# Attention on eight cores: values and sums leave PSUM by one ScalarE copy, and score banks are handed over two heads at a time

**Profile.** The page is one execution under the profiler, slowest core; times in us unless marked ns, Lnnn a source line. Parts: engine busy times, 40 slices in busy tenths (PEclk is TensorE's granted clock), DMA queues, the critical chain, the costliest instruction groups (busy, mean ns, idle before and its releaser), DMA issues. The chain is left out here.

```text
span 724.9 us, 8668 instructions; the slowest of 8 cores (718.0 to 724.9 us)
## 1 busy us (share of the span) xinstructions
PE 616.2 (85%) x3312; PEld 480.7 (66%) x3312; DVE 511.4 (71%) x867; ACT 423.4 (58%) x435; POOL 96.3 (13%) x88
## 2 busy tenths in 40 slices
PE   1597999999999999806896399989879589999998
PEld 1375777777788788605675265545447489998886
DVE  5989999999959997135369587786725656554542
ACT  5689998999699995014488444444442134443431
POOL 0000000000000000035454133334340000000000
PEclk9998999999999999956899558777899789999999
DMA  8943545454786544175300301010007045445541
GB/s 251 324 146 145 199 149 188 161 203 152 219 272 195 197 177 183 50 233 167 100 12 11 116 7 53 11 50 30 30 1 212 25 156 169 163 159 178 189 156 58
DMA packets 31561, 99.57 MB, mean 137 GB/s; under 512 B 4224, under 2 KB 5376, under 8 KB 31168
## 3 DMA queue, kind: packets, MB, share of 16 engines
q1 hardware_dynamic: 31136, 98.50, 40.7%
q0 software_dynamic: 384, 0.52, 0.3%
HBM read 72.79 MB, written 26.21 MB: 137 GB/s over the span
## 5 line engine op out<-in xcount | busy, mean ns | idle before, releaser
L319 ACT ACTIVATE f_wf<-f_wf 128x2048 f32<-128x2048 f32 (+1 forms) x144 | 244.6, 1764 | 13.1 <-DVE f_wf L435 12.1
L569 PE MATMUL f_ps<-f_xt,f_hilo 128*128 128x512 f32 x528 | 126.3, 396 | 4.2 <-DVE f_hilo L458 4.2
L600 PE MATMUL f_ps<-f_hilo,f_ht 128*128 128x512 f32 x528 | 120.9, 389 | 1.3 <-DVE f_hilo L458 1.3
L569 PEld LDWEIGHTS f_ps<-f_xt,f_hilo 128*128 128x128 f32 x528 | 100.8, 191 | 28.4 <-DVE f_hilo L458 4.6
L600 PEld LDWEIGHTS f_ps<-f_hilo,f_ht 128*128 128x128 f32 x528 | 99.0, 188 | 22.8 <-DVE f_hilo L458 1.7
L762 DVE TENSOR_TENSOR f_hilo<-f_wf,f_hilo 128x1024 fp32r<-128x1024 f32 x44 | 53.9, 1225 | 40.1 <-ACT f_hilo L851 40.0
L851 ACT ACTIVATE f_hilo<-f_wf 128x1024 fp32r<-128x1024 f32 x44 | 46.4, 1054 | 38.1 <-PE f_ps L927 31.7
L902 PE MATMUL f_ps<-f_xt,f_hilo 128*128 128x256 f32 x528 | 66.8, 283 | 0.0
L902 PEld LDWEIGHTS f_ps<-f_xt,f_hilo 128*128 128x128 f32 x528 | 64.8, 192 | 0.1
L1393 ACT ACTIVATE at_prob<-at_pst 128x512 f32<-128x512 f32 (+1 forms) x64 | 34.1, 543 | 52.5 <-PE at_pst L1547 37.4
L927 PE MATMUL f_ps<-f_hilo,f_ht 128*128 128x512 f32 x264 | 62.4, 395 | 0.0
(11 more groups left out here) (170 smaller groups left out, 822.5 us busy)
## 6 DMA issues: line engine op xcount, KB each, us to landing
f_wf<-codes SPq DMA_DIRECT2D x44, 512.0 KB, 5.1
weights<-f_wf SPq DMA_DIRECT2D x44, 512.0 KB, 2.7
f_wf<-weights SPq DMA_DIRECT2D x44, 512.0 KB, 3.7
qk_wnat<-w_qkv SPq DMA_DIRECT2D x12, 512.0 KB, 5.1
at_wnat<-w_o SPq DMA_DIRECT2D x8, 512.0 KB, 3.4
f_under_h<-x SPq DMA_DIRECT2D x4, 512.0 KB, 9.8
f_under_x<-x SPq DMA_DIRECT2D x1, 2048.0 KB, 13.4
x<-f_under_x SPq DMA_DIRECT2D x8, 256.0 KB, 3.2
```

The source lines that it names most:

```text
L319: act.activation(chunk(i), chunk(i), ACT.Prelu, scale=scale, bias=bias, alpha=alpha).then_inc(s_chain, 1)
L569: pe.matmul(out, w[wi][:, k, :], xt[:, xi, k, :], start=(k == 0 and wi == 0 and xi == 0), stop=False)
L600: ins = pe.matmul(out, ht[:, hi, j, t * P:(t + 1) * P], w[wi][:, jj, :], start=(j == 0 and hi == 0 and wi == 0), stop=False)
```

**Starting point.**

| what | value |
| --- | --- |
| time, median of 3 runs | 729.8 us (729.71 to 733.32) |
| the profiled execution's own time | 726.65 us |
| its span (slowest core, core 6) | 724.9 us |
| TensorE matmul busy | 616.2 us, 85% |
| VectorE busy | 511.4 us, 71% |
| ScalarE busy | 423.4 us, 58% |
| GpSimd busy | 96.3 us, 13% |
| mean granted TensorE clock, by core | 0.900 to 0.912 |

**Task.**

```python
x = L0_attn_hidden_states                      # (4, 512, 1024)
x = x + 0.5 * ffn(layernorm(x))                # NF4 weights with low-rank terms, 1024 -> 2752 -> 1024
x = x + attn(layernorm(x))
x = x + 0.5 * ffn(layernorm(x))

# attn: 32 heads of 32, 8 key/value heads (4 heads share one), rope on q and k
scores = jnp.einsum('bhqd,bhkd->bhqk', q, k) / math.sqrt(HEAD_DIM)
masked = jnp.where(causal, scores, NEG)
chunk_max = masked.reshape(b, N_HEADS, s, n_chunks, 16).max(axis=-1)
_, topk_idx = jax.lax.top_k(chunk_max, 8)      # 8 of 32 chunks for each query and head
allowed = causal & (tok_mask | init_mask | recent_mask)   # chosen chunks, first 128 keys, last 128 keys
attn = jax.nn.softmax(jnp.where(allowed, scores, NEG), axis=-1)
out = jnp.einsum('bhqk,bhkd->bhqd', attn, v)   # then out @ wo.T
```

**Change tried.** There are two parts. In the first, one ScalarE activation copies the whole bank `po` (128 x 512) to a tile `raw` in SBUF once the values and sums of a group are complete; VectorE takes the reciprocal and the product from `raw`; and TensorE waits for that copy, no longer for the product, before it writes `po` again. The copy of group G-1 stands at the end of ScalarE's step G, that of the last group before the last two `o_hi`. In the second part, TensorE signals the scores after heads 0 and 1 and again after heads 2 and 3, VectorE reduces each half on its own, and TensorE overwrites each half of `psc` as soon as that half of the reduction before has been signalled.

```diff
-        inv = m_.sb("inv", [P, 2, OWN])
+        raw = m_.sb("raw", [P, 2 * OWN])
...
+            def copy(G):
+                act.wait_ge(s_pv, G + 1)
+
+                after(act, s_o, G)
+                act.activation(raw[:], po[:, 0:2 * OWN], ACT.Copy).then_inc(s_raw, 1)
...
                     if kind == TURN and at == [0] and G >= 2:
                         o_hi(G - 2)
+                if G >= 1:
+                    copy(G - 1)
+            copy(N - 1)
             for G in range(N - 2, N):
                 o_hi(G)
...
-                dve.wait_ge(s_sc, turn + 1)
-                dve.tensor_reduce(cm[:, :, 0:nc_t], psc[:, :, 0:keys].rearrange("p h (c k) -> p h c k", k=CHUNK),
-                                  AX.X, ALU.max).then_inc(s_cm, 1)
+                for two in range(2):
+                    heads = slice(2 * two, 2 * two + 2)
+                    dve.wait_ge(s_sc, 2 * turn + two + 1)
+                    dve.tensor_reduce(cm[:, heads, 0:nc_t], psc[:, heads, 0:keys].rearrange("p h (c k) -> p h c k", k=CHUNK),
+                                      AX.X, ALU.max).then_inc(s_cm, 1)
 
                 after(dve, s_pa, turn - OT + 1)
-                dve.wait_ge(s_cm, turn + 1)
+                dve.wait_ge(s_cm, 2 * turn + 2)
...
             def divide(G):
-                dve.wait_ge(s_pv, G + 1)
+                dve.wait_ge(s_raw, G + 1)
+                dve.reciprocal(raw[:, OWN:2 * OWN], raw[:, OWN:2 * OWN]).then_inc(s_inv, 1)
+                dve.wait_ge(s_inv, G + 1)
 
                 after(dve, s_ol, G - 1)
-                dve.reciprocal(inv[:, G % 2, :], po[:, OWN:2 * OWN]).then_inc(s_inv, 1)
-                dve.wait_ge(s_inv, G + 1)
-                dve.tensor_tensor(o[:, G % 2, :], po[:, 0:OWN], inv[:, G % 2, :], ALU.mult).then_inc(s_o, 1)
+                dve.tensor_tensor(o[:, G % 2, :], raw[:, 0:OWN], raw[:, OWN:2 * OWN], ALU.mult).then_inc(s_o, 1)
...
-                after(pe, s_cm, nth(G, t))
                 for h in range(GROUP):
+                    if h % 2 == 0:
+                        after(pe, s_cm, 2 * nth(G, t) - 1 + h // 2 if nth(G, t) else 0)
                     pe.matmul(psc[:, h, 0:keys], qa[0:96, G, h, t * P:(t + 1) * P], ka[0:96, G, 0:keys],
                               start=True, stop=False)
 
                     ins = pe.matmul(psc[:, h, keys - P:keys], identb[:], laterb[:], start=False, stop=True)
-                ins.then_inc(s_sc, 1)
+                    if h % 2 == 1:
+                        ins.then_inc(s_sc, 1)
...
-                    after(pe, s_o, G)
+                    after(pe, s_raw, G)
...
-                            pe.wait_ge(s_cm, OT * N)
+                            pe.wait_ge(s_cm, 2 * OT * N)
```

More of the change, by code:

```diff
@@ L1302, in attend @@
         s_st, s_p, s_dg = m_.sem("scores_t"), m_.sem("prob"), m_.sem("diagonal")
+        s_raw = m_.sem("values_copied")
         s_pv, s_inv, s_o = m_.sem("values"), m_.sem("inverse_sums"), m_.sem("divided")
```

**Estimate beforehand.** It took TensorE, busy most of the attention stage and sometimes idle for VectorE, as the bound; 8.9 - 0.8 + 1 - 3.5 + 1.5, about 7 us, gave 722.8 us, between 715.5 and 729 us.

**After the run.** Run time went down by 2.5%.

| | before | after |
| --- | --- | --- |
| time, median of 4 runs each on the same chip | 730.52 us | 712.42 us (711.75 to 713.01) |
| ratio, with its 95% interval | | 0.9753 (0.972 to 0.9786) |
| the profiled execution's own time | 726.65 us | 711.75 us |
| its span (slowest core) | 724.9 us | 710.0 us |

The kernel became faster by 18.1 us; the interval says 15.6 to 20.5 us. The two profiled executions lie 14.9 us apart. From here on, "stretch of the values" is the time from the start of a core's first value matmul to the start of its last. The spans of the 8 cores fell by 14.7 us in the mean (721.2 to 706.6 us). Of this, 14.2 us lie in that stretch (108.1 to 93.9 us) and 1.1 us in the part of the attention stage ahead of it; what follows, projection and second feed-forward, shrank by 0.5 us, and the attention stage began 1.2 us later.

A forecast was written before the change was run, and what follows sets the result against it.

The forecast's parts named there:

- The wait for the value bank: Attention stage: 8.9 us of TensorE's waiting to overwrite the value bank goes, except about 0.8 us before the last group's values.
- The give-back at the penalties: Attention stage: with VectorE busy 14.19 of 16 us, TensorE partly waits for penalties instead; 3 to 4 us given back.
- The halves: Attention stage: earlier start of halved reductions gains 1 us where VectorE waits for scores; they add 0.1 us per call.
- The clock: Attention stage: fewer idle gaps may hold TensorE's granted clock up, worth 1 to 3 us, entered as 1.5.
- The way to the other side: Attention stage: VectorE is the limit; copy and extra reductions cost 8 us, making 738 us, or 734; slower has chance 0.05.

**Why the forecast of 722.8 us was right in its direction and missed in its size.**

The kernel was forecast at 722.8 us (715.5 to 729 us) and took 712.42 us, below that range, against 730.52 us before: a ratio of 0.9753 (0.972 to 0.9786).

**The main cause.** TensorE no longer waits for VectorE's product before it writes the value bank again; it waits for ScalarE's copy of 0.59 us. With the whole change in place and only this wait put back to the product, the kernel took 731.69 us, as much as the kernel before; the wait is then 12.5 us, against 9.0 us before. The copy without the halves took 718.28 us, the halves without the copy 727.91 us. Of the 14.2 us that the stretch of the values became shorter (108.1 to 93.9 us, mean of 8 cores), 6.5 us are idle time of TensorE (13.8 to 7.3 us), and 7.7 us are the same matmuls run faster (94.3 to 86.6 us busy), as the granted clock rose from 0.80 to 0.88. Some of the latter is lost ahead of the stretch, where the clock fell from 0.56 to 0.51 and TensorE's busy time rose by 2.1 us; over the whole program it fell by 5.3 us.

**The wait for the value bank.** The forecast let 8.9 us of waiting fall to 0.8 us. That was right: it went from 9.0 to 0.8 us in the mean of the cores, and the 0.8 us stands where it was forecast, ahead of the last group's values.

**The give-back at the penalties.** The forecast gave 3 to 4 us back, because TensorE would then wait for VectorE's penalties. That was right for the copy alone, where this wait grew from 4.6 to 8.8 us. With the halves, with which VectorE starts on the first two heads while TensorE still computes the others, it is 6.0 us. The forecast read the wait from VectorE being busy for 14.19 of 16 us, but 2.29 of these are one operation of 64 columns that takes 0.19 us as a rule. In the stretch of the values of all 8 cores, each of the 18 waits for the penalties before the change, and each of the 26 after it, ends within 2 us after a short VectorE operation that was drawn out in this way, until a write of GpSimd had ended (the last section has the rows). So these traces point to such collisions rather than to a full VectorE; no run tests this.

**The halves.** They were put at 1 us. Alone they make no difference that the interval bears out (0.9971, 0.9925 to 1.0016). On top of the copy the profiled executions show 3.0 us in the stretch of the values (96.9 to 93.9 us) and 1.4 us ahead of it (31.1 to 29.7 us). So by the traces this term was too small by some 3 us. Alone, the halves shortened the same two parts by 2.0 and 1.6 us, so it is not shown that they are worth more once the copy is there. The measured times put the step from the copy alone to the whole change at 5.9 us, but with overlapping intervals.

**The clock: the step that failed.** It was in the sum as the least certain term, 1 to 3 us, entered as 1.5 us. It was worth 7.7 us in the stretch of the values, more than the idle time itself. Idle and give-back terms together came to 8.9 - 0.8 + 1 - 3.5 = 5.6 us against 6.5 us measured, so nearly all of the miss that the traces show is this term. The rows to size it stood in the profile before. On core 6 two neighbouring stretches had granted clocks of 0.54 and 0.99 (near 1.2 and near 2.4 GHz), and the same eight value matmuls took 1.08 us in the one and 0.64 us in the other:

```profile
486.38 1.08 PE L1559 MATMUL at_po<-at_prob,qkv_va 128*32 128x256 f32 x8
...
503.41 0.64 PE L1559 MATMUL at_po<-at_prob,qkv_va 128*32 128x256 f32 x8
```

At a mean clock of 0.80, 40% of the stretch was at the lower level (0.6 x 1.00 + 0.4 x 0.50 = 0.80), 43 of 108 us. TensorE was busy for 87% of the stretch (94.3 of 108.1 us), and the value matmuls take 41% less time at the higher level, so by an estimate up to 15 us were to be had. How much of that would come was not to be read from the profile before. At 0.88 the lower level has 24% of 93.9 us, 23 us: 20 us less, which by the same estimate is 7 us, beside the 7.7 us measured.

That the gaps set the clock is shown by three runs, not only read from the two traces. With 12 small matmuls put into the gap of the kernel before, the clock rose to 0.85 and the kernel became faster, 725.32 us (0.9906 to 0.9977), though it did more. With the same matmuls where TensorE does not wait, the clock was 0.81 and the kernel slower, 731.97 us (1.0026 to 1.0072). With them in the gap that the change had left, the clock rose from 0.88 to 0.93 and the time stayed at 712.02 us in spite of 72 more matmuls.

The Trainium skill, "TensorE: Matmul & The Clock Gate", Part 1, says of TensorE: "the default state is throttled, and activity releases the throttle." The traces agree: before the change, on core 2, the granted clock was 0.50 from 400 to 420 us, where TensorE was busy for 15.0 of 20 us, and 1.00 from 200 to 300 us, where it was busy throughout.

**The way to the other side** that the forecast named was that VectorE is the real limit and the longer hand-over costs 8 us. It did not come: the extra reductions did cost 0.2 us per group (32.3 to 33.7 us for all of them, core 2), and VectorE's busy time in the whole program rose from 512.3 to 515.8 us in the mean of the cores, but this did not set the time. Although VectorE now waits for the copy, its waits on core 2 from 420 to 520 us came to 14.5 us against 16.8 us before.

**What stays open.** The traces account for 14.9 us between the slowest cores, the medians differ by 18.1 us; the part between was not traced. Timed again beside the experiments, the kernel before took 728.67 and 728.21 us, so the true gain may be some 2 us smaller than 18.1 us, which still leaves it more than twice the 7 us forecast. How the clock would fare with no gap at all was not tried, as the wait for the penalties is left in every kernel.

**What to carry to other kernels.**

Where the granted clock of a stretch lies well below 1, cost a wait of TensorE twice: as idle time, and as matmuls that run at the lower clock after it. Here, in the stretch of the values, the second was 7.7 us beside 6.5 us. When a PSUM bank is held by a slow reader on a busy engine, let an engine with time to spare copy it out and release it by the copy; here 0.59 us of ScalarE took the place of a 1.75 us reciprocal and a 0.42 us product and the queue ahead of them. The next wait in line then takes part of the gain, so measure both parts together and apart, and look at what stands right ahead of that wait before calling its engine full.

**What the runs showed of the hardware that was not expected.**

Small matmuls whose results nobody reads, put where TensorE waits, made the kernel before faster by 0.6% (0.9941, 0.9906 to 0.9977), and 72 of them in the kernel after cost nothing that the intervals show (0.9775, 0.9744 to 0.9806, beside 0.9753, 0.972 to 0.9786). No gap in the stretch of the values of the kernel before was longer than 2.4 us, and still the clock fell. On core 6 it was 1.00 from 470 to 480 us, and then came two gaps (start us, us, [idle before]):

```profile
481.81 1.11 PE L1530 MATMUL at_pa<-qkv_ident,at_added 128*128 128x128 f32 x4 [1.87 <-DVE at_added L1453]
484.27 1.08 PE L1559 MATMUL at_po<-at_prob,qkv_va 128*32 128x256 f32 x8 [1.35 <-DVE at_o L1464]
```

From 482 to 498 us the granted clock was 0.50, although TensorE was busy for 14.7 of these 16 us.

The reciprocal of 128 x 256 took 1.75 us from SBUF as from PSUM.

A VectorE operation of 64 columns, 0.19 us as a rule, took 2.29 us when GpSimd wrote the low part of a piece of the output weights. The timeline of core 6 of the kernel before (start us, us, [idle before]) has there:

```profile
512.30 2.35 POOL L1355 TENSOR_TENSOR at_wt<-at_wnat,at_wt 128x1024 fp32r<-128x1024 f32 x1
512.42 2.29 DVE L1451 TENSOR_SCALAR at_pen<-at_left 128x64 f32<-128x64 f32 x1
...
515.16 0.73 PE L1530 MATMUL at_pa<-qkv_ident,at_added 128*128 128x128 f32 x4 [1.87 <-DVE at_added L1453]
```

The two operations end within 0.1 us of each other, and TensorE's wait of 1.87 us for the penalties ends 0.45 us later. The same stands ahead of every wait for the penalties in the stretch of the values, in each of the kernels and on each core. That the one holds the other up is read from these traces; no run here tests it, nor what it would bring to move GpSimd's write elsewhere.

The Trainium skill, "SBUF — State Buffer", section "SBUF: two separate sides", calls the port pair that the two engines share "an exclusive lock, not a bandwidth split": a VectorE operation in a mode that uses two ports, or with two SBUF inputs beside a GpSimd operation that reads SBUF, competes with GpSimd for it, and whichever starts first has it for its whole instruction. The order and the ends of the two rows agree with that; which mode VectorE ran in, the trace does not show.
